# A vision tower with routed experts on one core: no zeros between indirect DMAs, inner values in two parts, second projections a group later

## The chip, the cores and the metric

The kernel runs on one core of a Trainium2 chip. The metric is device time in microseconds (us) of one execution. Three timed runs of the kernel before have a median of 995.35 us (995.26 to 999.89). One execution was profiled: its own time is 991.62 us and its span, from the first instruction to the last, 989.8 us. The names of the engines in the profile are PE (TensorE; PEld are its weight loads), DVE (VectorE), ACT (ScalarE), POOL (GpSimd) and SP (SyncE, which issues most of the DMAs).

## What is computed

Sixteen images of 128 x 512 pass through a patch embedding, one attention block over channels and one block of routed experts, all in float32:

```
h = patch_embedding(x) + pos                       # 16 images, 1024 tokens, 64 values each
h = h + attention(layernorm(h))                    # 8 heads; keys softmaxed over tokens, queries over channels
z = layernorm(h)
probs = softmax(z @ gate_w + gate_b)               # 16 experts
top_probs, top_idx = top_k(probs, 2); top_probs /= sum(top_probs)
hidden = silu(z @ w1[e]) * (z @ w2[e])             # 64 -> 128, for the two experts e of a token
h = h + sum over the two experts: top_prob * (hidden @ w3[e])    # 128 -> 64
```

The reference computes every expert for every token and weighs most of them with zero. The kernel computes only the two that count: it sorts the tokens by expert.

## The kernel before

The images are worked in eight pairs, m = 0 to 7. A pair has 2048 tokens and so 4096 rows for the experts (each token twice). The rows go to 48 tiles of 128 rows, where all rows of a tile belong to one expert; four tiles are a group (`GROUP = 4`), and a pair has twelve groups (`GROUPS = 12`), 96 in all.

*The path of a pair.* After embedding, attention and gating, TensorE, VectorE and ScalarE work out for every row its place in the sorted order (`place`) and for every tile its expert (`owner`). GpSimd writes the normed tokens with 32 indirect DMAs of 128 rows each to `rows_scratch` in DRAM (`scatter`, issue in L495). Then the groups follow. After the last of them is stored, GpSimd fetches the results of the experts back in token order with 32 indirect DMAs (`gather`, issue in L513), ScalarE weighs the first one (`weigh`, L633), VectorE the second and adds (`sum_up`, L970 and L974), and SP stores the result. L974 adds 128 x 256 values at once.

*The path of a group g.* SP loads its 512 rows (`load_rows`) and, in this order,
- TensorE transposes the four tiles into one bank of PSUM (`turn`, L1135), and ScalarE copies the bank to `rowsT` (`turn` of ScalarE, L600).
- TensorE reads the four experts' numbers into registers and runs the first projections (`project_in`, L1150): per tile two matmuls, with the high and the low part of the expert's w1 and w2 side by side, into `h_ps`, 128 x 1024 values or two banks, for both products of the four tiles. One signal, `h_done`, follows the last of the eight matmuls.
- ScalarE computes the tanh of the first product (`activate`, L608, one instruction over 128 x 512), VectorE forms the inner values with two instructions over 128 x 512 (`multiply`, L958 and L961).
- TensorE transposes the inner values (`turn_hidden`, L1160), ScalarE copies them to `hidT` (`copy_hidT`, L616).
- TensorE runs the second projections (`project_out`, L1167, eight instructions on the chip), ScalarE copies the result (`copy_y`, L621, 128 x 256), and SP stores it to `y_scratch` in DRAM (`store_y`).

`h_ps`, `turn_ps`, `hidT_ps` and `y_ps` exist once; `rowsT`, `hid`, `hidT` and `y` twice; `rows` three times.

*The order of work.* It is written out by hand: steps s = 0, 1, 2, ..., and each engine runs its own list for each step. A step works on group g = s - 22 (`LAG = 22`). TensorE's list is: project_in(g), turn_hidden(g-1), the attention work that is due in this step, turn(g+1), attention due at half the step, project_out(g-1), and attention due at three quarters. ScalarE's list is: attention, copy_y(g-2), activate(g), copy_hidT(g-1), turn(g+1), and the rest of attention. The attention of the next pairs is spread over the steps by tables (`PLANS`, one for each pair); a pair's takes some 13 to 19 steps, and after the last pair's only groups remain. GpSimd's work is spread too: the 32 indirect DMAs of a scatter or a gather lie over six steps, with six, six, four, six, six and four of them (`columns_at`, two per column). At the start of each step GpSimd waits for the transposes of that step's group, the one line `wait(pool, "rowsT_ps_ready", s - LAG + 1)` (L526).

*The zeros.* Ahead of each of the 512 indirect DMAs GpSimd runs `pause()` (L477 to L481). It waits until the pause before has ended and fills a buffer `idle`, 128 x 192, which nobody reads, with zeros (a MEMSET, L480).

Of the kernel before, what the change touches and what calls it, by code (L numbers as in the profile page):

```python
# [15 lines left out]
P = 128  # L16
# [80 lines left out]
GROUPS_ALL = GROUPS * PAIRS  # L97


def vit_kernel(nc, x, tok_w, tok_b, pos, wk, bk, wq, bq, wv, bv, wr, br, gate_w, gate_b, w1, w2, w3, out):  # L100
# [3 lines left out]
    with ExitStack() as ctx:  # L104
# [115 lines left out]
        idle = sb("idle", [P, 192])  # L220
# [19 lines left out]
        def rows_of(place):  # L240
# [26 lines left out]
            part_ready gated_ready result_ready idled""".split()  # L267
# [161 lines left out]
        def _(pool):  # L429
# [45 lines left out]
            pauses = [0]  # L475

            def pause():  # L477

                wait(pool, "idled", pauses[0])
                gp.memset(idle[:, :], 0.0).then_inc(S["idled"], 1)  # L480
                pauses[0] += 1  # L481

            def scatter(m, j):
# [9 lines left out]
                for r in range(2):  # L493
                    pause()
# [4 lines left out]
            def gather(m, j):  # L499
# [11 lines left out]
                for r in range(2):  # L511
                    pause()
# [20 lines left out]
        def _(act):  # L533
# [63 lines left out]
            def turn(g):  # L597
                wait(act, "rowsT_ps_ready", g + 1)
                wait(act, "h_done", g - 1)
                sc.activation(rowsT[g % 2][:, :], turn_ps[:, :], ACT.Copy).then_inc(S["rowsT_ready"], 1)  # L600

            def activate(g):
                wait(act, "h_done", g + 1)
                wait(act, "twice_done", g)
                if g == 0:
                    for n in range(3):
                        act.wait_ge(rows_zeroed[n], 16)
                sc.activation(tanh[:, :, :], h_ps[:, :].rearrange("p (j n h) -> p j n h", j=GROUP, n=2)[:, :, 0, :],  # L608
                              ACT.Tanh, scale=0.5).then_inc(S["tanh_done"], 1)
# [54 lines left out]
        def _(dve):  # L664
# [280 lines left out]
            def find_owners(m):  # L945
                wait(dve, "owner_ps_ready", m + 1)
                if m >= 3:
                    wait(dve, "h_done", GROUPS * (m - 2))
# [42 lines left out]
        def _(pe):  # L991
# [146 lines left out]
            def project_in(g):  # L1138
# [8 lines left out]
                wait(pe, "hid_done", g)  # L1147
                for j, e in enumerate(experts[g]):
                    for w, first in ((w_hi, True), (w_lo, False)):
                        mm = te.matmul(h_ps[:, j * 256:(j + 1) * 256], rowsT[g % 2][:, j * P:(j + 1) * P],  # L1150
# [62 lines left out]
```

## Time and profile before

| | |
|---|---|
| median of the timed runs | 995.35 us (995.26 to 999.89) |
| profiled execution, own time | 991.62 us |
| its span | 989.8 us |
| mean clock granted to TensorE | 0.786 of full speed |
| PE busy | 679.4 us, 69% of the span, 3844 instructions |
| PEld (weight loads) busy | 560.6 us, 57% |
| DVE busy | 425.7 us, 43% |
| ACT busy | 340.6 us, 34% |
| POOL busy | 659.1 us, 67% |
| of that L495, indirect DMAs of the scatters | 252.6 us, 256 of them |
| of that L513, gathers in the page's largest group | 218.5 us, 224 of 256 |
| of that L480, zeros | 140.1 us, 512 of them |

Matmuls and weight loads overlap, so the busy times of PE and PEld are not added. No engine is busy all the time. Busy shares are means over stages that differ: until about 164 us there is the attention of the first pairs and no group, from about 164 to 763 us groups and attention run together, from 763 to 912 us groups and the last indirect DMAs but little attention, then the last groups alone, and from 937 us to the end the gathers of the last pair. "Releaser" or "<-" behind a wait names the instruction whose signal ended it; "remote" or "another core or an unknown queue" stands where the trace has a signal but no instruction beside it that sent it at that time; "issue" where nothing that the profile shows was waited for.

### The profile page before, as it was taken

How to read it: one execution, taken by the hardware profiler on the slowest of the kernel's cores; microseconds unless marked ns; L12 is line 12 of the kernel's file. 1: busy time of each engine (PE TensorE's matmuls, PEld its weight loads, DVE VectorE, ACT ScalarE, POOL GpSimd, SP SyncE). 2: the span in 40 equal slices, each digit the busy share in tenths (PEclk: the TensorE clock that was granted, in tenths of full speed). 3: DMA queues.
4: the chain of work that ended last, by engine and by line, in shares of the span. 5: the costliest groups of instructions: out<-in, count | busy, mean ns of one | idle time of the engine just before them, and what ended most of it. 6: DMA issues, size and time to landing. Idle time of an engine off the chain costs nothing.

```text
span 989.8 us, 14389 instructions
## 1 busy us (share of the span) xinstructions
PE 679.4 (69%) x3844; PEld 560.6 (57%) x3844; DVE 425.7 (43%) x1045; ACT 340.6 (34%) x657; POOL 659.1 (67%) x1052
## 2 busy tenths in 40 slices
PE   6866657886888868687767777987677555557500
PEld 3545345755775767566664667676666445556500
DVE  4755535461454643554455355453545132212511
ACT  2231112422442543434442344243433243323611
POOL 1050784848767578858887678857885878686185
PEclk9877867797798777887889788787967667767855
DMA  2892312315332633244332533253333234233221
GB/s 62 170 340 84 100 45 78 92 52 144 98 86 46 146 106 88 70 101 124 112 79 60 135 102 88 59 123 92 100 75 80 80 98 96 67 70 83 61 42 31
DMA packets 168871, 93.20 MB, mean 94 GB/s; under 512 B 99680, under 2 KB 152928, under 8 KB 168800
## 3 DMA queue, kind: packets, MB, share of 16 engines
q1 hardware_dynamic: 151632, 66.71, 25.8%
q0 software_dynamic: 16384, 25.20, 9.7%
q8 instruction: 39, 0.64, 0.3%
q10 hardware_dynamic: 784, 0.39, 0.2%
q14 instruction: 32, 0.26, 0.1%
HBM read 45.06 MB, written 47.19 MB: 93 GB/s over the span
## 4 chain that ended last, share of the span: by engine, by line
PE 43%; another core or an unknown queue 21%; issue 15%; DVE 10%; ACT 6%; POOL 4%; DMA 0%; POOLq 0%; ACTq 0%; DVEq 0%
PE h_ps L1150 11%; PE y_ps L1167 7%; PE wide_ps L1019 5%; PE hidT_ps L1160 4%; PE turn_ps L1135 3%; POOL sums L513 3%; PE wide_ps L1039 3%; ACT hidT_all L616 1%; PE side_ps L1086 1%; ACT sums L633 1%; PE wide_ps L1025 1%; POOL idle L480 1%; PE wide_ps L1036 1%; ACT rowsT L600 1%
## 5 line engine op out<-in xcount | busy, mean ns | idle before, releaser
L495 POOL DMA_INDIRECT rows_scratch<-z_parts,place x256 | 252.6, 987 | 44.0 <-issue 42.0
L480 POOL MEMSET idle<- 128x192 f32 x512 | 140.1, 274 | 192.0 <-issue 70.9
L513 POOL DMA_INDIRECT sums<-y_scratch,place x224 | 218.5, 975 | 36.6 <-issue 33.2
L1150 PE MATMUL h_ps<-w_hi,rowsT 128*128 x384 | 137.6, 376 | 98.1 <-issue 53.1
L1167 PE MATMUL y_ps<-w_sb,hidT_all 128*128 x768 | 125.5, 315 | 92.1 <-issue 49.4
L1167 PEld LDWEIGHTS y_ps<-w_sb,hidT_all 128*128 128x128 f32 x768 | 116.1, 229 | 111.1 <-issue 110.4
L958 DVE SCALAR_TENSOR_TENSOR twice_y<-tanh,h_ps 128x512 f32<-128x512 f32 x96 | 65.9, 686 | 252.6 <-ACT tanh L608 127.0
L1150 PEld LDWEIGHTS h_ps<-w_hi,rowsT 128*128 128x128 f32 x384 | 94.2, 245 | 114.2 <-issue 113.5
L1150 PE MATMUL h_ps<-w_lo,rowsT 128*128 x384 | 126.8, 345 | 0.0
L600 ACT ACTIVATE rowsT<-turn_ps 128x512 fp32r<-128x512 f32 x96 | 57.4, 598 | 173.9 <-remote 105.7
L608 ACT ACTIVATE tanh<-h_ps 128x512 f32<-128x512 f32 x96 | 57.3, 597 | 163.8 <-remote 79.0
L1150 PEld LDWEIGHTS h_ps<-w_lo,rowsT 128*128 128x128 f32 x384 | 97.2, 253 | 0.0
L1160 PE MATMUL hidT_ps<-ident,hid_all 128*128 128x128 f32 x384 | 80.1, 346 | 0.7 <-issue 0.6
L1135 PE MATMUL turn_ps<-ident,rows_all 128*128 128x128 f32 x384 | 71.3, 316 | 2.6 <-issue 2.6
L616 ACT ACTIVATE hidT_all<-hidT_ps 128x512 f32<-128x512 f32 x96 | 57.2, 596 | 38.0 <-remote 24.9
L961 DVE SCALAR_TENSOR_TENSOR hid_all<-twice_y,h_ps 128x512 f32<-128x512 f32 x96 | 65.9, 687 | 3.3
L621 ACT ACTIVATE twice_y<-y_ps 128x256 f32<-128x256 f32 x96 | 36.7, 383 | 85.1 <-remote 58.0
L1135 PEld LDWEIGHTS turn_ps<-ident,rows_all 128*128 128x128 f32 x384 | 55.3, 166 | 15.1 <-issue 13.9
L1019 PE MATMUL wide_ps<-w_patch,x_cols 64*128 64x512 f32 x224 | 60.0, 649 | 3.8 <-DVE w_patch L683 3.1
L1160 PEld LDWEIGHTS hidT_ps<-ident,hid_all 128*128 128x128 f32 x384 | 60.6, 179 | 1.4 <-issue 1.3
L970 DVE SCALAR_TENSOR_TENSOR sums<-sums,gate 128x64 f32<-128x64 f32 x112 | 24.5, 280 | 80.0 <-ACT sums L633 50.8
L633 ACT ACTIVATE sums<-sums,mean_all,gate 128x64 f32<-128x64 f32 x112 | 39.9, 431 | 39.1 <-DMA sums<-y_scratch,place 39.1
(251 smaller groups left out, 950.2 us busy)
## 6 DMA issues: line engine op xcount, KB each, us to landing
rows_all<-rows_scratch SPq DMA_DIRECT2D x96, 256.0 KB
y_scratch<-twice_y SPq DMA_DIRECT2D x96, 128.0 KB
rows_scratch<-tanh SPq DMA_DIRECT2D x3, 3072.0 KB, 19.3
xi_scratch<-xi SPq DMA_DIRECT2D x16, 256.0 KB
rows_scratch<-z_parts,place POOLq DMA_INDIRECT x256
hx<-xi_scratch SPq DMA_DIRECT2D x14, 256.0 KB
sums<-y_scratch,place POOLq DMA_INDIRECT x224
out<-sums SPq DMA_DIRECT2D x56, 64.0 KB
```

Source lines behind the costliest of these rows:

```text
L480: gp.memset(idle[:, :], 0.0).then_inc(S["idled"], 1)
L495: gp.indirect_dma_start(rows_dram[n], bass.IndirectOffsetOnAxis(ap=place[m % RING][:, r, j:j + 1], axis=0), z_parts[m % 2][:, j // 2, j % ...
L513: gp.indirect_dma_start(y_of[r][apart(m)][:, j // 2, j % 2, :], None, y_dram[m % 3], bass.IndirectOffsetOnAxis(ap=place[m % RING][:, r, j: ...
L600: sc.activation(rowsT[g % 2][:, :], turn_ps[:, :], ACT.Copy).then_inc(S["rowsT_ready"], 1)
L616: sc.activation(hidT[g % 2][:, :], hidT_ps[:, :], ACT.Copy).then_inc(S["hidT_ready"], 1)
L958: ve.scalar_tensor_tensor(twice[:, :, :], tanh[:, :, :], 1.0, halves[:, :, 0, :], ALU.add, ALU.mult).then_inc(S["twice_done"], 1)
L961: ve.scalar_tensor_tensor(hid[g % 2][:, :, :], twice[:, :, :], 0.5, halves[:, :, 1, :], ALU.mult, ALU.mult).then_inc(S["hid_done"], 1)
L1019: te.matmul(wide_ps[:, b * 512:(b + 1) * 512], x_cols[second(m)][half, j, :], w_patch[half, j, :, :].rearrange("p t e -> p (t e)"), start= ...
L1135: mm = te.transpose(turn_ps[:, j * P:(j + 1) * P], rows[g % 3][:, j, :, :].rearrange("p n e -> p (n e)"), ident[:, :])
L1150: mm = te.matmul(h_ps[:, j * 256:(j + 1) * 256], rowsT[g % 2][:, j * P:(j + 1) * P], w[:, bass.ds(e, 1), :, :].rearrange("d a n h -> d (a ...
L1160: mm = te.transpose(hidT_ps[:, j * P:(j + 1) * P], hid[g % 2][:, j, :], ident[:, :])
L1167: mm = te.matmul(y_ps[:, j * E:(j + 1) * E], hidT[g % 2][:, j * P:(j + 1) * P], w3_sb[:, bass.ds(e, 1), :].rearrange("h a d -> h (a d)"), ...
```

## The change

The change does three things. The four parts of the diff below belong to them in this order.

1. `pause()`, its two calls, the buffer `idle` and its signal go. Indirect DMAs follow one another directly.
2. A group's inner values are worked in two parts of two tiles, `HALVES`; each part has one of the two banks of `h_ps`. TensorE signals `h_done` after the fourth and after the eighth matmul and waits ahead of each four only for the inner values that lie in the same bank (of the group before). ScalarE runs two tanhs of 128 x 256, VectorE four instructions of that size. TensorE's transposes of the inner values wait for both parts, as before for the one.
3. Second projections move: TensorE runs project_out(g-2) right behind project_in(g), where it ran project_out(g-1) late in the step. ScalarE's copy of their result, copy_y(g-2), stands behind activate(g) now and stood ahead of it.

TensorE's list is then: project_in(g), project_out(g-2), turn_hidden(g-1), attention, turn(g+1), attention due at half, attention due at three quarters. ScalarE's is: attention, activate(g), copy_y(g-2), copy_hidT(g-1), turn(g+1), and the rest. All other waits are the same, counted in halves where they count `h_done`.

```
+HALVES = (slice(0, GROUP // 2), slice(GROUP // 2, GROUP))
...
-        idle = sb("idle", [P, 192])
...
-            def pause():
-                wait(pool, "idled", pauses[0])
-                gp.memset(idle[:, :], 0.0).then_inc(S["idled"], 1)
-                pauses[0] += 1
...
             def scatter(m, j):
...
                 for r in range(2):
-                    pause()
                     gp.indirect_dma_start(rows_dram[n], bass.IndirectOffsetOnAxis(ap=place[m % RING][:, r, j:j + 1], axis=0),
...
             def gather(m, j):
...
                 for r in range(2):
-                    pause()
                     gp.indirect_dma_start(y_of[r][apart(m)][:, j // 2, j % 2, :], None, y_dram[m % 3],
...
             def activate(g):          # ScalarE
-                wait(act, "h_done", g + 1)
-                wait(act, "twice_done", g)
...
-                sc.activation(tanh[:, :, :], h_ps[:, :].rearrange(...)[:, :, 0, :], ACT.Tanh, scale=0.5).then_inc(S["tanh_done"], 1)
+                for i, j in enumerate(HALVES):
+                    wait(act, "h_done", 2 * g + i + 1)
+                    wait(act, "twice_done", 2 * g + i - 1)
+                    sc.activation(tanh[:, j, :], h_ps[:, :].rearrange(...)[:, j, 0, :], ACT.Tanh, scale=0.5).then_inc(S["tanh_done"], 1)
...
+                if 0 <= g < GROUPS_ALL:
+                    activate(g)
                 if 0 <= g - 2 < GROUPS_ALL:
                     copy_y(g - 2)
-                if 0 <= g < GROUPS_ALL:
-                    activate(g)
...
             def multiply(g):          # VectorE
-                wait(dve, "tanh_done", g + 1)
-                wait(dve, "hid_done", g)
...
-                ve.scalar_tensor_tensor(twice[:, :, :], tanh[:, :, :], 1.0, halves[:, :, 0, :], ALU.add, ALU.mult).then_inc(S["twice_done"], 1)
-                wait(dve, "twice_done", g + 1)
                 wait(dve, "hidT_ps_ready", g - 1)
-                ve.scalar_tensor_tensor(hid[g % 2][:, :, :], twice[:, :, :], 0.5, halves[:, :, 1, :], ALU.mult, ALU.mult).then_inc(S["hid_done"], 1)
+                for i, j in enumerate(HALVES):
+                    wait(dve, "tanh_done", 2 * g + i + 1)
+                    wait(dve, "hid_done", 2 * g + i - 1)
+                    ve.scalar_tensor_tensor(twice[:, j, :], tanh[:, j, :], 1.0, halves[:, j, 0, :], ALU.add, ALU.mult).then_inc(S["twice_done"], 1)
+                    wait(dve, "twice_done", 2 * g + i + 1)
+                    ve.scalar_tensor_tensor(hid[g % 2][:, j, :], twice[:, j, :], 0.5, halves[:, j, 1, :], ALU.mult, ALU.mult).then_inc(S["hid_done"], 1)
...
             def project_in(g):        # TensorE
...
-                wait(pe, "hid_done", g)
-                for j, e in enumerate(experts[g]):
-                    for w, first in ((w_hi, True), (w_lo, False)):
-                        mm = te.matmul(...)
-                mm.then_inc(S["h_done"], 1)
+                for i, half in enumerate(HALVES):
+                    wait(pe, "hid_done", 2 * g + i - 1)
+                    for j in range(half.start, half.stop):
+                        for w, first in ((w_hi, True), (w_lo, False)):
+                            mm = te.matmul(...)
+                    mm.then_inc(S["h_done"], 1)
...
                 if 0 <= g < GROUPS_ALL:
                     project_in(g)
+                if 0 <= g - 2 < GROUPS_ALL:
+                    project_out(g - 2)
                 if 0 <= g - 1 < GROUPS_ALL:
                     turn_hidden(g - 1)
...
-                if 0 <= g - 1 < GROUPS_ALL:
-                    project_out(g - 1)
                 for m, k in steps_at(s):
                     attend(m, k + 0.75)
```

## Rows read from the trace of the kernel before

**Rows 1.** The page's chain that ended last: shares of the span.

```profile
PE 43%; another core or an unknown queue 21%; issue 15%; DVE 10%; ACT 6%; POOL 4%; DMA 0%; POOLq 0%; ACTq 0%; DVEq 0%
```

**Rows 2.** Chain of waits by line: 164 to 763, 763 to 912 us.

```profile
by line: another core or an unknown queue 23.4%; issue 14.7%; PE h_ps L1150 13.6%; PE y_ps L1167 7.1%; PE hidT_ps L1160 5.5%; PE wide_ps L1019 4.9%; PE turn_ps L1135 4.0%; PE wide_ps L1039 3.3%; PE side_ps L1086 1.5%; ACT rowsT L600 1.3%; A
...
by line: another core or an unknown queue 37.4%; issue 22.1%; PE y_ps L1167 14.3%; PE h_ps L1150 13.2%; PE hidT_ps L1160 5.5%; PE turn_ps L1135 3.8%; ACT hidT_all L616 2.9%; ACT sums L633 1.0%; PE side_ps L1096 0.2%; ACT tanh L608 0.2%; ACT
```

**Rows 3.** ScalarE's timeline: start us, length us, instruction, idle before it.

```profile
780.63 0.60 ACT L608 ACTIVATE tanh<-h_ps 128x512 f32<-128x512 f32 x1 [3.27 <-remote]
783.46 0.60 ACT L616 ACTIVATE hidT_all<-hidT_ps 128x512 f32<-128x512 f32 x1 [2.23 <-remote]
784.90 0.60 ACT L600 ACTIVATE rowsT<-turn_ps 128x512 fp32r<-128x512 f32 x1 [0.85 <-remote]
```

**Rows 4.** Timeline of TensorE over the same stretch.

```profile
776.48 0.41 PE L1150 MATMUL h_ps<-w_lo,rowsT 128*128 x1
...
777.54 1.06 PE L1135 MATMUL turn_ps<-ident,rows_all 128*128 128x128 f32 x4
784.19 1.97 PE L1167 MATMUL y_ps<-w_sb,hidT_all 128*128 x8 [5.59 <-issue]
```

**Rows 5.** Timeline of GpSimd over the same stretch.

```profile
780.01 0.97 POOL L495 DMA_INDIRECT rows_scratch<-z_parts,place  x1 [0.16 <-POOL idle L480]
780.98 0.28 POOL L480 MEMSET idle<- 128x192 f32 x1
781.42 0.97 POOL L495 DMA_INDIRECT rows_scratch<-z_parts,place  x1 [0.17 <-issue]
```

**Rows 6.** Timelines of GpSimd and ScalarE where a burst ends.

```profile
608.65 0.95 POOL L513 DMA_INDIRECT sums<-y_scratch,place  x1 [0.17 <-POOL idle L480]
...
610.62 0.60 ACT L600 ACTIVATE rowsT<-turn_ps 128x512 fp32r<-128x512 f32 x1 [6.28 <-remote]
...
610.64 0.26 POOL L480 MEMSET idle<- 128x192 f32 x1 [1.04 <-remote]
```

**Rows 7.** Two stretches: busy us (instructions) by engine, granted clock, DMA.

```profile
164.00:763.00 599.00, 465.51 (x2778) 390.47 (x2778) 284.37 (x676) 233.77 (x449) 441.64 (x702) 0.82 0.36 94
763.00:912.00 149.00, 88.26 (x458) 79.52 (x458) 32.05 (x62) 46.11 (x95) 118.24 (x192) 0.69 0.33 83
```

**Rows 8.** The same stretches, L1150 alone: TensorE, its weight loads.

```profile
164.00:763.00 599.00, 115.69 (x584) 98.16 (x584) 0.82 0.36 94
763.00:912.00 149.00, 33.70 (x152) 28.71 (x152) 0.69 0.33 83
```

**Rows 9.** The same stretches, L480 alone: GpSimd.

```profile
164.00:763.00 599.00, 95.79 (x351) 0.82 0.36 94
763.00:912.00 149.00, 26.33 (x96) 0.69 0.33 83
```

**Rows 10.** TensorE's timeline: first matmuls of two undisturbed groups.

```profile
912.39 0.38 PE L1150 MATMUL h_ps<-w_hi,rowsT 128*128 x1 [1.07 <-issue]
...
917.02 0.56 PE L1150 MATMUL h_ps<-w_hi,rowsT 128*128 x1 [1.04 <-issue]
```

**Rows 11.** GpSimd's timeline: first and last of the last 32 gathers.

```profile
937.51 0.95 POOL L513 DMA_INDIRECT sums<-y_scratch,place  x1 [0.40 <-issue]
...
980.66 0.95 POOL L513 DMA_INDIRECT sums<-y_scratch,place  x1 [0.17 <-issue]
```

**Rows 12.** Groups of instructions: count, busy us, mean ns, idle before.

```profile
L621 ACT ACTIVATE twice_y<-y_ps 128x256 f32<-128x256 f32 x96 | 36.7, 383 | 85.1 <-remote 58.0
...
L958 DVE SCALAR_TENSOR_TENSOR twice_y<-tanh,h_ps 128x512 f32<-128x512 f32 x96 | 65.9, 686 | 252.6 <-ACT tanh L608 127.0
...
L974 DVE TENSOR_TENSOR sums<-sums,h 128x256 f32<-128x256 f32 x28 | 11.9, 426 | 1.0
```

**Rows 13.** Who waited for whom: us in total, times, longest.

```profile
PE y_ps L1167 <- ACT hidT_all L616: 42.6, 20, 7.8
...
PE h_ps L1150 <- DVE hid_all L961: 12.4, 5, 3.3
```

More of the change, by code:

```diff
@@ L266, in vit_kernel @@
             rowsT_ps_ready rowsT_ready h_done tanh_done twice_done hid_done hidT_ps_ready hidT_ready y_done y_ready
-            part_ready gated_ready result_ready idled""".split()
+            part_ready gated_ready result_ready""".split()
         S = {n: sem(n) for n in names}
@@ L473, in split_experts @@
                                      ALU.subtract).then_inc(S["experts_ready"], 1)
-            pauses = [0]
-            def pause():
-                wait(pool, "idled", pauses[0])
-                gp.memset(idle[:, :], 0.0).then_inc(S["idled"], 1)
-                pauses[0] += 1
             def scatter(m, j):
@@ L598, in turn @@
                 wait(act, "rowsT_ps_ready", g + 1)
-                wait(act, "h_done", g - 1)
+                wait(act, "h_done", 2 * (g - 1))
                 sc.activation(rowsT[g % 2][:, :], turn_ps[:, :], ACT.Copy).then_inc(S["rowsT_ready"], 1)
             def activate(g):
-                wait(act, "h_done", g + 1)
-                wait(act, "twice_done", g)
                 if g == 0:
@@ L607, in activate @@
                         act.wait_ge(rows_zeroed[n], 16)
-                sc.activation(tanh[:, :, :], h_ps[:, :].rearrange("p (j n h) -> p j n h", j=GROUP, n=2)[:, :, 0, :],
-                              ACT.Tanh, scale=0.5).then_inc(S["tanh_done"], 1)
+                for i, j in enumerate(HALVES):
+                    wait(act, "h_done", 2 * g + i + 1)
+                    wait(act, "twice_done", 2 * g + i - 1)
+                    sc.activation(tanh[:, j, :], h_ps[:, :].rearrange("p (j n h) -> p j n h", j=GROUP, n=2)[:, j, 0, :],
+                                  ACT.Tanh, scale=0.5).then_inc(S["tanh_done"], 1)
             def copy_hidT(g):
@@ L947, in find_owners @@
                 if m >= 3:
-                    wait(dve, "h_done", GROUPS * (m - 2))
+                    wait(dve, "h_done", 2 * GROUPS * (m - 2))
                 ve.tensor_scalar(owner[m % 3][:, :], sides[second(m)][0:1, 258:258 + TILES], float(EXPERTS - 1), None,
@@ L1146, in project_in @@
                 wait(pe, "rowsT_ready", g + 1)
-                wait(pe, "hid_done", g)
-                for j, e in enumerate(experts[g]):
-                    for w, first in ((w_hi, True), (w_lo, False)):
-                        mm = te.matmul(h_ps[:, j * 256:(j + 1) * 256], rowsT[g % 2][:, j * P:(j + 1) * P],
-                                       w[:, bass.ds(e, 1), :, :].rearrange("d a n h -> d (a n h)"), start=first, stop=not first)
-                mm.then_inc(S["h_done"], 1)
+                for i, half in enumerate(HALVES):
+                    wait(pe, "hid_done", 2 * g + i - 1)
+                    for j in range(half.start, half.stop):
+                        for w, first in ((w_hi, True), (w_lo, False)):
+                            mm = te.matmul(h_ps[:, j * 256:(j + 1) * 256], rowsT[g % 2][:, j * P:(j + 1) * P],
+                                           w[:, bass.ds(experts[g][j], 1), :, :].rearrange("d a n h -> d (a n h)"), start=first, stop=not first)
+                    mm.then_inc(S["h_done"], 1)
             def turn_hidden(g):
-                wait(pe, "hid_done", g + 1)
+                wait(pe, "hid_done", 2 * g + 2)
                 wait(pe, "hidT_ready", g)
```

## The prediction, made before the change was run

> **What bounds the kernel now.** I read the chain of waits first. Its largest share beside TensorE's own 43% is "another core or an unknown queue", 21% [rows 1]. One core runs, so this is time in which an engine waited for a signal whose sender the trace does not place. Split by stretch, it is 23.4% of 164 to 763 us and 37.4% of 763 to 912 us [rows 2]. That is 140 and 56 us.
>
> The timelines of three engines say what it is. At 776.48 TensorE starts the last first projection of a group, then the hidden turns, then the row turns (777.54, 1.06 us), and after them it has nothing until 784.19 [rows 4]. All three products are complete by 778.6. ScalarE, which copies them out, starts the tanh at 780.63, the hidden copy at 783.46 and the row copy at 784.90, each with idle time "remote" in front of it [rows 3]. GpSimd meanwhile issues indirect DMAs at 780.01 and 781.42, a memset between them [rows 5]: a spacing of 1.41 us (1.39 in the gathers; I reckon with 1.40) [rows 11]. ScalarE's last two starts lie 2.83 and 1.44 us after the one before, two spacings and one. So TensorE's completion signals reach ScalarE late while GpSimd issues, about one in each spacing or two. Where a burst of indirect DMAs ends they come at once: the last of one burst ends at 608.65 + 0.95 = 609.60, and at 610.62 and 610.64 ScalarE's row copy and GpSimd both go on [rows 6], 1.0 us later. GpSimd waits in each step for the row turns of that step's group (L526), so its own bursts hold up the signal that starts the next one.
>
> Then the busy times by stretch [rows 7]. From 164 to 763 us TensorE runs 73 groups (584 matmuls of L1150, of which a group has eight) [rows 8] and GpSimd is busy 441.6 of 599 us; from 763 to 912 us it is 19 groups and 118.2 of 149 us. Busy time understates GpSimd, which issues at a spacing: 0.97 us of indirect DMA, 0.28 of memset, and 0.16 to 0.17 idle before the next indirect DMA [rows 5].
>
> **What each side needs.** With the numbers of SCATTER and GATHER a step with such work issues 5.33 indirect DMAs (32 over six steps). From 763 to 912 us there are 96 memsets, each with its indirect DMA [rows 9], in 18 steps: 96 x 1.40 + 18 x 1.0 (the signal after each burst) = 152 us, against 149 measured. GpSimd sets this stretch; TensorE needs only 88.3 busy plus about 1.0 us of register loads ahead of each group (the idle time in front of 912.39 and 917.02) [rows 10], 107 us. (The granted clock is 0.82 and 0.69 of full speed in the two stretches [rows 7], between the levels of 1.2 and 2.4 GHz; less idling may raise it, for which I count nothing.) From 164 to 763 us there are 351 in 66 of 73 steps: 351 x 1.40 + 66 = 557 us, and TensorE needs 465.5 + 73 = 538. Both stand near 90% of 599 us; the 42 us over 557 is what two nearly full engines cost each other.
>
> **The change, part by part.**
> *No zeros.* 512 memsets go. No indirect DMA of this trace follows another directly, so the new spacing is bounded: not under 0.95 (the DMA's own length in the gathers) [rows 11], not over 1.40 (if something under the memset takes that time anyway). I take 1.13 for scatters and 1.11 for gathers, the length plus the 0.16 that stands before each one today. From 763 to 912 us GpSimd then needs 96 x 1.13 + 18 = 126 us and still sets the pace; as the sum above came out 2% too long I take 125: 24 us less (0 to 42, the end at which TensorE's 107 is last). From 164 to 763 us it needs 351 x 1.13 + 66 = 463, so TensorE's 538 is last. If the whole 42 us of friction stays, the gain is 19; if none, 61; GpSimd is then 86% as loaded as TensorE, and I take half: 40 us. Ahead of 164 us a burst of 31 shortens, but attention of the second pair runs beside it and would find its signals held: 0, between -8 and +8. At the end, with TensorE done, 32 gathers run from 937.51 to 980.66 [rows 11], 31 spacings of 1.39; 31 x (1.39 - 1.11) = 9 us (0 to 14).
>
> *Two parts of a group, a bank each.* ScalarE's one tanh of 128x512, 0.60 us [rows 3], becomes two of 128x256; its copy of that size takes 0.383 [rows 12], so 0.17 us more. VectorE's two operations of 0.686 become four of about 0.426, as an addition of that size takes [rows 12], 0.33 us more. In return the first half of a group's inner values can be worked on while the second is multiplied. TensorE today waits 12.4 us in all for the inner values [rows 13], so there is little to win; where VectorE has attention work in front, the 0.33 shows. I charge 5 us of the 96 x 0.33 = 32 (0 to 32). TensorE issues the same eight matmuls, with one signal more.
>
> *Second projections a group later, behind the first.* Today project_out(g-1) needs the hidden copy of the same step: TensorE waits 42.6 us for it [rows 13], and in the stretch of rows 3 and 4 a late signal there costs it 5.59 us. Afterwards its input is a step old and that wait goes. What comes last instead is the row copy: turn(g+1) is now followed only by attention's half steps, so project_in(g+1) sees the signal, the 0.60 us copy and another signal, about 1.0 us, in full; ahead of it ScalarE has two tanhs, the copy of y (moved behind them) and the hidden copy. When all signals come at once that queue is 2 x 0.38 + 0.38 + 0.60 + 0.60 = 2.3 us. The register loads, 1.0 us before each group today, lie beside that wait. Against today's undisturbed group, 4.63 us from 912.39 to 917.02 [rows 10], this trades one exposed copy for another. The copy of y is ready two to three us later in its step, and with it SP's store; SP's queue is in order, so attention's stores and loads behind it in that step start as much later. GpSimd's gathers wait for the last store one step on. I count the reordering as nothing, -20 to +20 us; the late-signal part of the 42.6 us is already in the friction above.
>
> **Sum.** 40 + 24 + 9 - 5 = 68 us. The profiled execution took 991.62 us, 1.8 more than its span of 989.8; less 68 it is 923.6. The median of the timed runs is 3.7 us above the profiled one, which I add: 927 us. With the terms at their ends, 890 to 965.
>
> **Rivals.**
> *Signals starve (slower).* The memset may be what lets a signal through. For it: in rows 3 and 5 signals pass about once in a spacing, and a spacing has 0.44 us with no indirect DMA in it; without memsets 0.16 or less is left. Then no signal passes inside a burst, and a step waits 5.33 x 1.13 + 1.0 = 7.0 us wherever TensorE needs an answer within the step. The expert path no longer does, but attention does in about 7 of its 13 steps (queries, turns), 36 of the 66. Such a step then costs 7.0 plus half of TensorE's 7.4 (538 / 73), 10.7 against today's 8.2: 36 x 2.5 = +90. The other 30 gain 0.8 each, the late stretch 24, the end 9: +33, or 1028 us. It decides when more than about 1.6 us a step is lost in those 36. Against it: bursts end by themselves each step, and are shorter.
>
> *Nothing moves.* If the next indirect DMA cannot start sooner than 1.40 us after the one before, the change does not do what it says, and the rest cancels: 995 us, 985 to 1005. For it is only that no row shows two in direct succession; against it, a memset starts with no gap at an indirect DMA's end [rows 5].
>
> *Free run.* If the signals are late for another reason than GpSimd's work, and that reason goes with the restructuring, each stretch falls to what its fullest engine needs: 538 and 107, and the end gives 14: 61 + 42 + 14 = 117 us, or 878 us. Against it stands the 1.0 us between burst and signal in rows 6. The Trainium skill (SBUF — State Buffer, "Who interferes with whom") holds that DMA never contends with a compute engine and that only VectorE and GpSimd share ports. By that rule indirect DMAs would not disturb TensorE, the memsets would be dead time alone, and this rival would be the forecast; the trace does not agree, since ScalarE's starts keep step with GpSimd's spacing.
>
> **How the numbers follow.** The forecast has 0.53, starvation 0.22, the free run 0.15, nothing moves 0.10. No change means within 0.5% (about 5 us, what the timed runs can tell). Faster: 0.53 + 0.15 + 0.02 of "nothing moves" = 0.70; within 0.5%: 0.06; slower: 0.22 + 0.02 = 0.24. The forecast's own range is 890 to 965; to leave no more than 2 in 10 outside, the range goes down into the free run and up into the milder starvation: 868 to 1010.
>
> **What would show it.** In the changed profile: starts of indirect DMAs in a burst 1.0 to 1.15 us apart (1.40 is "nothing moves"); the last burst about 9 us shorter; the stretch after attention's end at about 6.6 us a group instead of 7.8; TensorE's wait for the hidden copy gone and one for the row copy grown; "remote" waits of ScalarE fewer in total. Wrong would be: these waits longer in total and TensorE idle until each burst's end (starvation), or a TensorE-bound middle that still takes 8 us a group, which would say that the friction was not GpSimd's.

## The result: slower by 1.25%

| | before | after |
|---|---|---|
| median of ten timed runs | 998.21 us | 1010.74 us (1004.19 to 1022.14) |
| ratio | | 1.0125, interval 1.0081 to 1.0169 |
| span of the profiled execution | 989.8 us | 1011.7 us |
| POOL busy | 659.1 us | 515.9 us |
| PE busy | 679.4 us | 681.5 us |
| ACT, DVE busy | 340.6, 425.7 us | 355.0, 446.2 us |

927 us was forecast, 868 to 1010 the range. GpSimd is 143 us less busy, and nobody gains by it. Ratios here and below leave out executions that took over 1.5% longer than the fastest of the same kernel, so a ratio is not always the quotient of two medians.

The first view is the chain of the kernel after, which answers to [rows 1]:

```profile
PE 46%; issue 18%; another core or an unknown queue 15%; DVE 9%; ACT 7%; POOL 3%; DMA 1%; ACTq 0%; POOLq 0%; DVEq 0%
```

The time behind signals without a placed sender fell from 21% to 15%, yet the span grew by 22 us. Where, the windows tell. These are the stretches of [rows 7] between the same groups (first projections of the 1st, 74th and 93rd group); columns as there.

```profile
171.00:789.00 618.00, 474.93 (x2771) 403.30 (x2772) 299.85 (x823) 244.64 (x521) 343.68 (x351) 0.80 0.35 91
789.00:941.50 152.50, 85.60 (x458) 79.53 (x458) 35.88 (x97) 48.26 (x112) 91.09 (x96) 0.64 0.32 80
```

The first group begins at 171.1 us, where it was 164.3: 6.8 us later. The middle takes 618 us (599 before), 19 more. The late stretch takes 152.5 (149), 3 more. What follows it, 70.2 us, is 7.6 less than the 77.8 from 912 to the end of before. Together 22 us, the difference of the spans.

The late stretch is the plainest: GpSimd is busy 91.1 us of 152.5, TensorE 85.6, and neither is faster. ScalarE's timeline in it, then GpSimd's and TensorE's (start, length, instruction, idle before it):

```profile
798.49 0.38 ACT L601 ACTIVATE tanh<-h_ps 128x256 f32<-128x256 f32 x1 [2.40 <-remote]
807.03 0.38 ACT L614 ACTIVATE twice_y<-y_ps 128x256 f32<-128x256 f32 x1 [8.16 <-remote]
807.31 0.59 ACT L609 ACTIVATE hidT_all<-hidT_ps 128x512 f32<-128x512 f32 x1
807.79 0.60 ACT L591 ACTIVATE rowsT<-turn_ps 128x512 fp32r<-128x512 f32 x1
```

```profile
789.85 1.00 POOL L487 DMA_INDIRECT rows_scratch<-z_parts,place  x1 [11.43 <-issue]
791.15 0.97 POOL L487 DMA_INDIRECT rows_scratch<-z_parts,place  x1 [0.30 <-issue]
...
803.81 0.96 POOL L487 DMA_INDIRECT rows_scratch<-z_parts,place  x1 [0.30 <-issue]
807.39 0.96 POOL L487 DMA_INDIRECT rows_scratch<-z_parts,place  x1 [2.63 <-remote]
```

```profile
796.01 1.10 PE L1162 MATMUL y_ps<-w_sb,hidT_all 128*128 x8
796.95 0.60 PE L1155 MATMUL hidT_ps<-ident,hid_all 128*128 128x128 f32 x4
797.39 0.60 PE L1129 MATMUL turn_ps<-ident,rows_all 128*128 128x128 f32 x4
808.54 0.58 PE L1145 MATMUL h_ps<-w_hi,rowsT 128*128 x1 [10.55 <-ACT rowsT L591]
```

TensorE has issued the three products by 798.0. Twelve indirect DMAs run from 789.85 to 804.77. ScalarE gets the signals of all three at 807.03, 17.18 us after the burst's first DMA and 2.26 us after its last one's end; GpSimd itself waits 2.63 us for the third, and TensorE stands for 10.55. In the kernel before a signal came 1.0 us after the burst [rows 6]. So the burst got shorter, and the wait behind it longer. The same with bursts of six, the kernel before (first DMA; the last one and what follows are in [rows 6]) and then the kernel after, GpSimd and ScalarE:

```profile
601.66 0.98 POOL L513 DMA_INDIRECT sums<-y_scratch,place  x1 [0.15 <-issue]
```

```profile
837.90 0.97 POOL L504 DMA_INDIRECT sums<-y_scratch,place  x1 [1.78 <-PE turn_ps L1129]
...
844.19 0.94 POOL L504 DMA_INDIRECT sums<-y_scratch,place  x1 [0.30 <-issue]
...
846.45 0.60 ACT L609 ACTIVATE hidT_all<-hidT_ps 128x512 f32<-128x512 f32 x1 [3.18 <-remote]
```

Before: first DMA at 601.66, end of the last at 609.60, signal at 610.62, 8.96 us after the first. After: 837.90, 845.13, 846.45, 8.55 us. The burst lost 0.71 us, the hold 0.41.

Over all bursts, from the semaphore events of the two traces (the moment at which a signal of TensorE is counted against the modelled end of its matmul), the first late signal behind a burst comes this long after the burst's first DMA (median; bursts in brackets):

```
DMAs in the burst     4          6          10          12          16
before             6.25 (4)   8.80 (10)  14.61 (7)   17.42 (7)   23.19 (4)
after              5.76 (6)   8.63 (25)  14.45 (4)   17.01 (7)
```

Both rows are near 1.45 us times the count. With the zeros the DMAs started 1.40 us apart, so the hold looked like the burst itself; without them they start 1.26 us apart, and it does not follow. "Late sum" below is the sum of all such delays over 0.3 us: 816 us before, 757 after. It is a rough measure. The ends of matmuls are modelled, and not every signal has its event in a trace: about 84% of TensorE's have one in these two, 59 to 77% in the kernels below whose DMAs start 1.55 us or more apart.

### The profile page after: what moved, and what is told of

It reads as the page before. It is cut to its first block, busy times and chain, and to the rows that moved or that the text cites. A ratio compares the mean times of both kernels' runs of the same rounds, so it can differ in the third digit from the quotient of the medians.

```text
span 1011.7 us, 14179 instructions
## 1 busy us (share of the span) xinstructions
PE 681.5 (67%) x3844; PEld 569.4 (56%) x3844; DVE 446.2 (44%) x1237; ACT 355.0 (35%) x753; POOL 515.9 (51%) x540
## 3 DMA queue, kind: packets, MB, share of 16 engines
q1 hardware_dynamic: 151632, 66.71, 25.2%
## 4 chain that ended last, share of the span: by engine, by line
PE 46%; issue 18%; another core or an unknown queue 15%; DVE 9%; ACT 7%; POOL 3%; DMA 1%; ACTq 0%; POOLq 0%; DVEq 0%
PE h_ps L1145 12%; PE y_ps L1162 8%; PE wide_ps L1013 5%; PE hidT_ps L1155 4%; PE turn_ps L1129 3%; ACT rowsT L591 3%; POOL sums L504 3%; PE side_ps L1096 2%; PE side_ps L1080 1%; PE wide_ps L1033 1%; PE wide_ps L1105 1%; PE wide_ps L1074 1%; PE wide_ps L1075 1%; DVE ssq L782 1%
## 5 line engine op out<-in xcount | busy, mean ns | idle before, releaser
L487 POOL DMA_INDIRECT rows_scratch<-z_parts,place x256 | 249.6, 975 | 272.8 <-issue 139.5
L1145 PE MATMUL h_ps<-w_hi,rowsT 128*128 x384 | 139.7, 381 | 181.0 <-ACT rowsT L591 138.8
L953 DVE SCALAR_TENSOR_TENSOR twice_y<-tanh,h_ps 128x256 f32<-128x256 f32 x192 | 80.0, 417 | 181.8 <-issue 94.6
L1162 PE MATMUL y_ps<-w_sb,hidT_all 128*128 x768 | 139.0, 343 | 1.5 <-ACT hidT_all L609 1.5
L1162 PEld LDWEIGHTS y_ps<-w_sb,hidT_all 128*128 128x128 f32 x768 | 133.9, 262 | 4.1 <-issue 2.0
L601 ACT ACTIVATE tanh<-h_ps 128x256 f32<-128x256 f32 x192 | 71.1, 383 | 127.8 <-PE h_ps L1145 53.6
L955 DVE SCALAR_TENSOR_TENSOR hid_all<-twice_y,h_ps 128x256 f32<-128x256 f32 x192 | 80.8, 421 | 6.6
L1155 PE MATMUL hidT_ps<-ident,hid_all 128*128 128x128 f32 x384 | 78.0, 341 | 0.0
L1129 PE MATMUL turn_ps<-ident,rows_all 128*128 128x128 f32 x384 | 70.2, 313 | 0.6 <-issue 0.6
L1155 PEld LDWEIGHTS hidT_ps<-ident,hid_all 128*128 128x128 f32 x384 | 64.4, 205 | 0.0
L1013 PEld LDWEIGHTS wide_ps<-w_patch,x_cols 64*128 64x128 f32 x224 | 22.8, 199 | 23.3 <-issue 18.3
```

Of the source, the lines that this page charges most:

```text
L487: gp.indirect_dma_start(rows_dram[n], bass.IndirectOffsetOnAxis(ap=place[m % RING][:, r, j:j + 1], axis=0), z_parts[m % 2][:, j // 2, j % ...
L601: sc.activation(tanh[:, j, :], h_ps[:, :].rearrange("p (j n h) -> p j n h", j=GROUP, n=2)[:, j, 0, :], ACT.Tanh, scale=0.5).then_inc(S["ta ...
L953: ve.scalar_tensor_tensor(twice[:, j, :], tanh[:, j, :], 1.0, halves[:, j, 0, :], ALU.add, ALU.mult).then_inc(S["twice_done"], 1)
L955: ve.scalar_tensor_tensor(hid[g % 2][:, j, :], twice[:, j, :], 0.5, halves[:, j, 1, :], ALU.mult, ALU.mult).then_inc(S["hid_done"], 1)
L1013: te.matmul(wide_ps[:, b * 512:(b + 1) * 512], x_cols[second(m)][half, j, :], w_patch[half, j, :, :].rearrange("p t e -> p (t e)"), start= ...
L1129: mm = te.transpose(turn_ps[:, j * P:(j + 1) * P], rows[g % 3][:, j, :, :].rearrange("p n e -> p (n e)"), ident[:, :])
```

## Experiments

They are told roughly in the order in which they ran. Ratios are to the kernel before on the same chip; the runs were on several chips, and medians of the kernel before lay between 990 and 1006 us. Differences of 1 to 1.5% count only between runs on one chip.

### The change taken apart

Zeros left out alone:

```
-                    pause()            # in scatter and in gather, all else as before
```

> The kernel before with the zeros left out, nothing else. Theory H (each indirect DMA holds TensorE's signals back for about 1.45 us, counted from the burst's first, whatever stands between the DMAs; the zeros only used time in which the signals were held anyway, and let one through now and then): starts 1.25 to 1.27 us apart, burst ends earlier but the first late signal after a burst still at about 1.45 us times its count (8.7 for six, 17.4 for twelve); time 1.005 to 1.025 of before. Theory O (the new order and the halves are what cost; the zeros were dead time): 0.98 to 0.995.

Measured: 1.0279 (1.0221 to 1.0337), starts 1.26 us apart, first late signal 8.55 us after the first of six (14 bursts), 17.0 of twelve. Theory O is out, and the time is a little above the range of theory H. Leaving out the zeros alone costs at least as much as the whole change.

Halves and move alone, zeros kept, in the changed kernel:

```
+        idle = sb("idle", [P, 192])
+                    pause()            # ahead of each indirect DMA
```

> The changed kernel with the zeros put back: halves and the later second projections alone. Theory H: the reordering saves where signals come at once (undisturbed groups 3.9 us where before had 4.6 to 5.9) and a little elsewhere: 0.98 to 1.00 of before, so faster than the changed kernel by 1 to 3%. Theory O: 1.015 to 1.03, slower than the changed kernel, as the dead time is added again.

Measured: 1.0129 (1.0082 to 1.0176), between both. Theory H's half on the holds stands, its half on the order is wrong: with these zeros the new order gains nothing.

The halves alone, then the move alone:

```
+HALVES in project_in, activate and multiply; zeros and order as before

+                    project_out(g - 2)     # behind project_in(g); copy_y(g - 2) behind activate(g)
-                    project_out(g - 1)     # zeros as before, one part a group
```

> The kernel before with the inner values in two parts, zeros and order as before. Theory H: the first part's signal is one more that can be held, but the second decides: 0.995 to 1.01. Theory O: if the extra 0.5 us of ScalarE and VectorE a group and one more signal cost, 1.01 to 1.02.

> The kernel before with the second projections moved a group later and behind the first projections, and the copy of y behind the tanh; zeros kept, one part a group. Theory H: TensorE no longer needs a held signal twice in a step, 0.98 to 1.00. Theory O: the row copy comes last in each step and is exposed, 1.01 to 1.03.

Measured: 1.0001 (0.9961 to 1.0041) and 1.0111 (1.0049 to 1.0172). The halves cost nothing that shows; the move costs 1% at this spacing. Without zeros it may be the other way round: later the change without its halves was run (the second of these two edits, and `pause()` deleted).

> No zeros and the moved second projections, inner values in one part: the change without its halves. If the move is what makes the missing zeros cheaper (1.028 in the old order, 1.0125 with move and halves), 1.01 to 1.015 of before. If it is the halves, 1.025 to 1.04.

Measured: 1.015 (1.0067 to 1.0232), against 1.028 for no zeros in the old order. That would mean that the move, not the halves, takes back about half of what the missing zeros cost. It is not shown: the two ran on different chips, their intervals overlap, and their medians are 1012.39 and 1013.58 us.

### What a hold belongs to

```
-  IndirectOffsetOnAxis(ap=place[m % RING][:, r, j:j + 1], axis=0)
+  IndirectOffsetOnAxis(ap=place[m % RING][0:64, r, j:j + 1], axis=0)     # and 0:64 of the SBUF side
```

> The changed kernel with 64 rows in each indirect DMA instead of 128: the rows of the upper 64 partitions are neither scattered nor gathered, so half of that transfer is left out; the count of the instructions stays. Theory H by rows (the hold of 1.45 us is 128 rows' worth): the first late signal after a burst of six at about 4.4 us from its start, the stretch of the last scatters and gathers between 95 and 115 us instead of 152.7, the whole about 0.82 to 0.88 of before. Theory H by instruction (the hold belongs to the DMA, however few rows it has): still 8.7 us for six, whole 0.99 to 1.02. A theory in which the indirect DMAs are not what bounds the step (order or TensorE): 0.98 to 1.01 with holds that shrink.

Measured: 1.0241 (1.017 to 1.0312). GpSimd's first and last DMA of six, and ScalarE's row copy behind them:

```profile
878.46 0.89 POOL L504 DMA_INDIRECT sums<-y_scratch,place  x1 [1.87 <-remote]
...
884.47 0.90 POOL L504 DMA_INDIRECT sums<-y_scratch,place  x1 [0.30 <-issue]
...
887.05 0.60 ACT L591 ACTIVATE rowsT<-turn_ps 128x512 fp32r<-128x512 f32 x1 [0.83 <-remote]
```

Again 8.59 us, with half the rows; the median of 35 bursts of six is 8.57, and the DMAs start 1.20 us apart. The bytes of these DMAs fell from 25.2 to 12.6 MB, the number of their packets stayed at 32 each. The hold belongs to the instruction or its packets, not to its rows, and shorter spacing again brings nothing.

Then GpSimd's own wait for the held signal was set a group earlier, in the changed kernel:

```
-                    wait(pool, "rowsT_ps_ready", s - LAG + 1)
+                    wait(pool, "rowsT_ps_ready", s - LAG)
```

> The changed kernel with GpSimd's wait at the start of each step one group earlier, so that its DMAs need not wait for a signal that they themselves hold back. Theory H: bursts run into one another, fewer signals pass inside, and the total of holds (5.33 x 1.45 us a step) stays: 0.99 to 1.03 of before, with bursts of 12 and more. If the wait at the burst's end is what costs, 1 us a step in some 84 steps: 0.92 to 0.95.

Measured: 1.0744 (1.0661 to 1.0828), worse than either theory gave; late sum 885 us, the largest of all. So GpSimd's idle time ahead of a burst was no loss.

### More time between the DMAs

If the holds join up, spacing them out should break them. The changed kernel with longer zeros:

```
+        idle = sb("idle", [P, 288])    # then 576, 384, 432
+                    pause()            # ahead of each indirect DMA
```

> The changed kernel with longer zeros put back, 128 x 288 instead of 128 x 192: starts about 1.52 us apart, just above the 1.45 us of hold. Theory H (holds queue up behind one another, and a signal passes where the queue is empty): signals pass in nearly every spacing, the late sum falls from about 590 us to under 400, and what GpSimd's slower pace costs is given back: 0.99 to 1.015 of before. Rival P (only GpSimd's pace counts, late signals or not): 96 DMAs at 0.12 us more in the last stretch and 351 in the middle, 50 us: 1.05 to 1.07.

> The same with zeros of 128 x 576: starts about 1.8 us apart. Both theories: slower, 1.08 to 1.14, as GpSimd's own pace of 5.33 x 1.8 = 9.6 us a step is the longest. They differ in the signals: theory H has them at most some 1.5 us late, the late sum under 250 us; if a hold lasts as long as the burst whatever the spacing, medians of 3 us and more stay for signals that are due late in a burst.

Measured, 128 x 288: 0.9969 (0.993 to 1.0009), starts 1.48 us apart, late sum 623 us; the time came as theory H had it, the signals did not. 128 x 576: 1.0066 (1.0027 to 1.0105), starts 1.73 us apart, late sum 2 us. Not "at most 1.5 us late": not late at all. Both theories gave 8 to 14% slower for it. GpSimd, TensorE's stretches and the chain of that kernel:

```profile
500.56 0.59 POOL L482 MEMSET idle<- 128x576 f32 x1
501.32 0.97 POOL L497 DMA_INDIRECT rows_scratch<-z_parts,place  x1 [0.16 <-issue]
```

```profile
168.00:744.00 576.00, 440.72 (x2771) 370.73 (x2772) 306.36 (x822) 244.38 (x522) 521.99 (x657) 0.83 0.37 97
744.00:880.00 136.00, 71.79 (x462) 65.46 (x463) 35.50 (x98) 47.83 (x114) 122.86 (x159) 0.72 0.33 85
```

```profile
POOL 74%; issue 9%; PE 8%; DVE 3%; DMA 2%; ACT 2%; POOLq 0%; ACTq 0%
```

The unknown queue is gone from the chain. The stretches of 618 and 152.5 us take 576 and 136, although GpSimd issues at its slowest; what they give is lost at the end, where GpSimd alone works off what it is behind: the last group's first projection starts at 891 us, the last gather at 1003. So between 1.48 and 1.73 us lies an edge, and the best is the shortest spacing beyond it.

> The changed kernel with zeros of 128 x 384: starts 1.56 us apart, 0.05 to 0.08 above the spacing at which all signals were still held (1.49) and 0.17 below the one at which none was late (1.73). Theory S (a signal is held only while the next indirect DMA starts before the packets of the one before have started, about 1.55 us after its own start): on the edge; late sum anywhere between 20 and 500 us, time 0.95 to 0.99 of before. Rival R (holds shrink steadily with the spacing): late sum about 400 us, 0.99 to 1.00.

> The same with zeros of 128 x 432: starts 1.605 us apart. Theory S: no signal more than 1 us late, late sum under 20 us; GpSimd then issues almost without a break, 103 + 512 x 1.605 + 10 = 935 us at least, 0.94 to 0.965 of before. Rival R: late sum 250 to 350 us, median late of half a us within bursts, 0.98 to 1.00.

> The same, and no zeros in the last pair's 32 gathers, when TensorE has nothing left to do: 32 x 0.34 = 11 us less than with them, 0.93 to 0.955 of before by theory S; by rival R 0.97 to 0.99.

```
+                    if m < PAIRS - 1:      # in gather: no zeros for the last pair ("tail")
+                        pause()
```

> The kernel before with zeros of 128 x 432 and nothing else. Theory S: signals are not held in the old order either, so most of the gain comes without the new order and the halves: 0.945 to 0.98, and the difference to the changed kernel with the same zeros is what order and halves are worth. If the new order is what gains once signals are prompt: 0.98 to 1.00.

Measured, in this order: 0.9371 (0.927 to 0.9471), 921.76 us, late sum 13 us; 0.9654 (0.9533 to 0.9775), 947.02 us, 4 us; 0.953 (0.9423 to 0.9636), 936.9 us, under 1 us; 0.9647 (0.951 to 0.9784), 947.96 us, 12 us. Rival R (a steady fall with the spacing) is out: from 1.48 to 1.56 us the late sum falls from 623 to 13 here, and to some 140 to 150 in two more kernels with 1.56 us below. The chain and two starts of the kernel with 128 x 384:

```profile
POOL 78%; issue 9%; PE 6%; DVE 3%; DMA 2%; ACT 1%; POOLq 1%; ACTq 0%
```

```profile
501.85 0.43 POOL L482 MEMSET idle<- 128x384 f32 x1
502.44 0.95 POOL L515 DMA_INDIRECT sums<-y_scratch,place  x1 [0.16 <-issue]
503.39 0.43 POOL L482 MEMSET idle<- 128x384 f32 x1
503.99 0.95 POOL L515 DMA_INDIRECT sums<-y_scratch,place  x1 [0.16 <-issue]
```

GpSimd now works nearly without a break, and the time follows from it: first DMA at 105.8, 512 x 1.56 = 799, some 10 us for the last sums and stores make 915; the span is 923.3. TensorE's own work got shorter as well. Between the first projections of the 1st, 74th and 93rd group, columns as in [rows 7]:

```profile
162.00:681.20 519.20, 424.95 (x2771) 350.27 (x2771) 303.02 (x822) 245.09 (x521) 465.39 (x658) 0.88 0.41 107
681.20:806.50 125.30, 68.61 (x458) 62.05 (x459) 35.61 (x98) 47.64 (x112) 112.07 (x162) 0.76 0.36 92
```

The same matmuls keep TensorE busy for 425.0 and 68.6 us, where it was 465.5 and 88.3 before, and the granted clock is 0.88 and 0.76 against 0.82 and 0.69, between its two levels (1.2 and 2.4 GHz). The middle gained 80 us, and TensorE's busy time in it fell by 41. How much of the gain is the clock's stays open. The kernel with 128 x 576 above speaks for the signals: at 0.83, hardly more than the 0.82 of before, its middle still took 576 us where it was 599.

### Time, or zeros?

A long fill could free the signals in another way than by its length. Two short ones in place of one:

```
+        idle = sb("idle", [P, 32])     # then 96
+                    pause()
+                    pause()
```

> The changed kernel with two short fills of 128 x 32 ahead of each indirect DMA in place of one long one, each waiting for the one before: about as much time between the DMAs as with zeros of 128 x 384 (starts 1.53 to 1.6 us apart), with a sixth of the zeros. Theory S (time between the starts decides, not what fills it): late sum under 60 us, 0.93 to 0.96 of before. Rival Z (a long fill itself lets signals through, or keeps the next DMA's descriptors back): lateness as with 128 x 192, late sum above 400 us, 0.99 to 1.02.

Measured: 1.0262 (1.0181 to 1.0343), late sum 658 us. It decides nothing, because the starts came out 1.44 us apart, where both theories have the signals held. So with 128 x 96, twice:

> The changed kernel with two fills of 128 x 96 ahead of each indirect DMA: together as many zeros as before had, but in two instructions, which makes the starts 1.54 to 1.56 us apart (two of 128 x 32 came out at 1.44). Theory S (the time between the starts decides): late sum under 150 us, 0.93 to 0.95 of before. Rival Z (only one long fill frees the signals): late sum above 500 us, 1.00 to 1.03.

Measured: 0.9273 (0.9206 to 0.9339), 927.26 us, late sum 217 us; GpSimd's starts are 1.53 to 1.56 us apart:

```profile
500.93 0.43 POOL L482 MEMSET idle<- 128x96 f32 x2
501.52 0.95 POOL L517 DMA_INDIRECT sums<-y_scratch,place  x1 [0.15 <-issue]
502.46 0.43 POOL L482 MEMSET idle<- 128x96 f32 x2
503.05 0.95 POOL L517 DMA_INDIRECT sums<-y_scratch,place  x1 [0.16 <-issue]
```

As many zeros as before had, 0.13 to 0.16 us more time, 7% faster. Time between the starts decides, and rival Z is out. The late sum is above what was expected (under 150 us), so this spacing stands right on the edge.

### The best version

> The changed kernel with zeros of 128 x 384, except in the last pair's 32 gathers. Theory S: 32 x 0.28 = 9 us less than with zeros there, about 0.925 to 0.935 of before. If those gathers' signals matter to what still runs beside them, the same or more: 0.935 to 0.95.

> The same with zeros of 128 x 336: starts about 1.51 us apart. Theory S with its edge below that: GpSimd's pace alone, 480 x 0.04 = 19 us less again, 0.905 to 0.92 of before. With the edge above it: signals held as at 1.49, late sum 300 us and more, 0.95 to 1.00.

> The kernel before, its order and one part a group, with zeros of 128 x 384 except in the last 32 gathers. If GpSimd's pace alone bounds a kernel whose signals are prompt, the same as the changed kernel with these zeros: 0.91 to 0.925 of before. If the new order and the halves are worth something then (about 1 us less in an undisturbed group), 0.925 to 0.95.

Measured: 128 x 384 but none in the last 32 gathers, 0.918 (0.9113 to 0.9246), 917.1 us, a little better than either case gave. 128 x 336 likewise, starts 1.51 to 1.52 us apart: 0.9425 (0.9322 to 0.9528), median 949.1 us, late sum 445 us in an execution of 960.47 us; between what the two cases gave. The old order with 128 x 384 and no zeros in the last 32 gathers: 0.9174 (0.9102 to 0.9247), 918.64 us, late sum about 140 us. The last one and the first beat the kernel before by 8%, and are alike: where GpSimd's pace is the bound, order and halves are worth nothing that shows.

The series in one table (the changed kernel; "tail" is without zeros in the last 32 gathers):

```
zeros         median spacing   late sum   ratio    median us   of before, same chip
none              1.26 us        757      1.0125    1010.74     998.21
128 x 192         1.40           592      1.0129     998.96     990.35
128 x 288         1.48           623      0.9969    1003.63    1006.36
128 x 336 tail    1.52           445      0.9425     949.10     998.83
128 x 384         1.56            13      0.9371     921.76     997.82
128 x 384 tail    1.56           149      0.918      917.10     998.83
128 x 432         1.60             4      0.9654     947.02     997.82
128 x 432 tail    1.60             0      0.953      936.90     997.82
128 x 576         1.73             2      1.0066    1011.69    1006.36
```

For the three rows with 997.82 the quotient of the two medians is 0.924, 0.949 and 0.939, so 128 x 384 with and without zeros in the tail lie nearer to each other than their ratios. Up to 1.48 us the late sum does not order the times (816 us in the kernel before, at 1.0, and 592 with 128 x 192, at 1.0129); the step lies between 1.48 and 1.56 us.

## Why the prediction was wrong, step by step

**What bounds the kernel.** The reading that TensorE's signals are late while GpSimd issues was right; the runs at 1.56 us show that it was worth 6 to 8%, the higher clock included. What failed is the next step, on which the sum rests: "GpSimd sets this stretch", priced as 96 x 1.40 + 18 x 1.0, with the spacing as the price of a DMA. The price is a hold of about 1.45 us for each DMA from the burst's first on, which shortening the spacing leaves alone. At 1.40 us the two prices could not be told apart in one trace. 96 x 1.45 is 139 us, and 0.36 us from a signal to the next burst (807.03 to 807.39 above) in 18 steps makes it 146. The late stretch took 149 to 154 us in all nine kernels whose DMAs start 1.20 to 1.44 us apart and whose GpSimd waits where it did before: zeros or none, old order or new, 64 rows or 128.

**No zeros, spacing.** Forecast 1.13 and 1.11 us; measured 1.27 (791.15 to 789.85 is 1.30, later ones 1.26) and 1.25. The idle time ahead of a DMA is 0.30 us when a DMA precedes it, not the 0.16 that follows a memset.

**Late stretch,** 24 us less forecast, 3 more measured: the step above. **Middle,** 40 less forecast, 19 more measured: the friction of 42 us that was to be halved was not; that it is the same hold is argued from the runs at 1.56 us, in three of which this stretch took 518 to 519 us. They also show that TensorE's need of 538 us, which was to come last here, was too high: it was priced at the clock of the kernel before. **Ahead of the first group,** bounds of 8 us either way, 6.8 more measured. **Tail,** 9 us less forecast. GpSimd's first and last of the 32 gathers:

```profile
963.41 0.94 POOL L504 DMA_INDIRECT sums<-y_scratch,place  x1 [24.15 <-ACT xi L626]
...
1002.61 0.94 POOL L504 DMA_INDIRECT sums<-y_scratch,place  x1 [0.30 <-issue]
```

39.20 us against 43.15 [rows 11], 4.0 less: the mechanism held, and its size was the 0.30 us again. **The range.** The 890 to 965 us called "the terms at their ends" are not that: the ends of all terms, added up, give 850 to 1036 us.

**Two parts of a group,** 5 us charged; alone 1.0001 with half a per cent either way, so 5 us more or less could not be seen.

**Second projections,** counted as nothing, within 20 us: 1.0111 alone is 11 us more, inside. The exchange came as told: TensorE waited 42.6 us for the hidden copy [rows 13], and the page's group of the second projections (busy, mean ns, idle before and its main releaser) now has 1.5:

```profile
L1162 PE MATMUL y_ps<-w_sb,hidT_all 128*128 x768 | 139.0, 343 | 1.5 <-ACT hidT_all L609 1.5
```

For the row copy it waited 32.5 us, and now 138.8 (the list of waits, before and after: us, times, longest):

```profile
PE h_ps L1150 <- ACT rowsT L600: 32.5, 17, 4.7
```

```profile
PE h_ps L1145 <- ACT rowsT L591: 138.8, 57, 10.6
```

The first matmuls of two undisturbed groups, after:

```profile
941.51 0.38 PE L1145 MATMUL h_ps<-w_hi,rowsT 128*128 x1 [1.40 <-ACT rowsT L591]
...
945.41 0.38 PE L1145 MATMUL h_ps<-w_hi,rowsT 128*128 x1 [0.83 <-ACT rowsT L591]
```

An undisturbed group takes 3.90 us where it took 4.63 [rows 10]: there the exchange gained, though only three groups are undisturbed.

**The rivals.** Starvation had the sign, 1028 us against 1010.7. Its place was right in part: the long delays end behind a burst, but signals do pass inside one (the tanh at 798.49 above was released there, and most of those due early are prompt, see below). Its price was not: it let a burst end at 5.33 x 1.13 + 1.0 = 7.0 us, where 5.33 x 1.45 gives 7.7, and it saw in the memset a gate, where two_96 shows that only time counts. "Nothing moves" had named the other half, that something under the memset takes the time anyway, but tied it to GpSimd's starts, which did move. The free run was the largest prize, and it lay on the other side: not fewer zeros but more. The Trainium skill (SBUF — State Buffer, "Who interferes with whom") states, in an account of SBUF's ports, that DMA never contends with a compute engine. For the length of ScalarE's copy the traces agree: 128 x 512 takes its 0.60 us at every spacing. What the prediction held against the rule is the lateness of TensorE's signals, and that was there at 1.40 us between DMAs (late sum 816 us) and gone at 1.73 (2 us).

**Left open.** Why TensorE's signals stand behind indirect DMAs, and only they (those of ScalarE and VectorE were prompt throughout), no trace shows; as the ends of matmuls are modelled, a held signal is not told from a matmul that ends late. The DMA packets narrow it down. In all these traces an indirect DMA's first packet starts 1.61 to 1.67 us (median) after the DMA itself and never under 1.52 with 128 rows (1.46 with 64), whether the DMAs are 1.20 or 1.73 us apart. So the transfers keep GpSimd's pace inside a burst, and it is not they that take 1.45 us each. The edge lies about where the spacing reaches this delay, so that the next DMA no longer starts ahead of the packets of the one before. That is theory S of the expectations; it fits, but nothing here shows how one should hold the other. Why signals due in the first 2 us of a burst are nearly all prompt (over 90% in the changed kernel, 29% of those due after 4 to 6 us) is open too. The move costs 1.1% at 1.40 us and is worth nothing that shows at 1.56; what it does at 1.26, and why, is not shown. Nor is it settled how the missing zeros alone come to 2.8%: the late sum is 790 us against 816, and the holds are as long; of the 19.7 us between the two spans (1009.5 and 989.8) 6.8 lie ahead of the first group, where a burst of 32 runs beside attention, and 5.9 in the first six groups.

## What to carry to other kernels

When a wait ends a fixed time after something, measure that time from several starting points (the burst's first DMA, its last one's end) and over bursts of different length before pricing an edit; 1.45 us a DMA from the first stood in the trace of before, beside the 1.40 us that was taken for it. Dead time between instructions can be too short rather than too long: try it in both directions, for an edge between 1.48 and 1.56 us decided 6 to 8% here. An engine that became 143 us less busy and a kernel that became slower belong together where the engine's pace was never what the others waited for.

## What the runs showed of the hardware

- An indirect DMA of 128 rows mostly takes GpSimd 0.94 to 1.00 us, and the next one starts 0.30 us later if nothing stands between, 0.16 us after a memset. With 64 rows it takes 0.90 us.
- In the kernels whose indirect DMAs start 1.20 to 1.52 us apart, many of TensorE's completion signals reach the other engines late, by up to 22 us in the changed kernel. At 1.20 to 1.40 us the first late one behind a burst comes about 1.45 us times the count of DMAs after the burst's first. At 1.56 us the late sums are 13 to 149 us, at 1.60 us and more 0 to 12 us.
- The first packet of an indirect DMA starts 1.61 to 1.67 us (median) after the DMA, at every spacing from 1.20 to 1.73 us.
- A GpSimd memset of 128 x 192, 288, 384 and 576 values took 0.27, 0.35, 0.43 and 0.59 us.
